# Attention heads: the four partial sums of probabilities are added up by TensorE inside the turn instead of by VectorE

### What does this kernel compute?

```python
scores = jnp.einsum('bhid,bhjd->bhij', q * scale, k)
probs = jax.nn.softmax(scores, axis=-1)
attn = jnp.einsum('bhij,bhjd->bihd', probs, v)
...
out = jnp.einsum('bthe,bthk,ekd->btd', mask_o, attn, Wo)
```

### Which lines change?

The two last additions of VectorE (`join`, `total`) and the tile `sums` go. The turn multiplies the four partial sums, two halves of `sum_d` and two of `sum_p`, with the column of ones and accumulates them in PSUM: four products where there was one, for each of 16 groups of queries. `sum_d` and `sum_p` have two buffers each, and the first addition of a block waits for the turn two blocks back.

```diff
--- before.py
+++ after.py
@@ -466,7 +466,7 @@
     FREED_BY = {0: "turn", 2: "q", 4: "k", 6: "turn", 8: "k", 10: "k", 12: "k", 14: "turn", 20: "q", 22: "turn", 24: "q", 28: "q"}
     V_AT = {1: 0, 2: 1, 3: 2, 9: 3, 10: 4, 17: 5, 18: 6, 25: 7, 26: 8}
     NV = 2 * E - 1
-    DADDS, PADDS = 5, 3
+    DADDS, PADDS = 3, 3
     P_SLOT = 4
     Z0 = 2
     ROW = 16 * (P // 32)
@@ -479,7 +479,7 @@
     v = [sb(f"v{s}", [P, NKT, DH]) for s in (0, 1)]
     pool_tmp = sb("pool_tmp", [P, QT * E * DH])
     probs = sb("probs", [P, STEPS, 2, QB])
-    sum_d, sum_p, sums = sb("sum_d", [P, 2, QB]), sb("sum_p", [P, 2, QB]), sb("sums", [P, QB])
+    sum_d, sum_p = [sb(f"sum_d{s}", [P, 2, QB]) for s in (0, 1)], [sb(f"sum_p{s}", [P, 2, QB]) for s in (0, 1)]
     o_t = sb("o_t", [P, QB])
     o_n = [sb(f"o_n{s}", [P, QT, DH]) for s in (0, 1)]
     m_parts = sb("m_parts", [P, NKT, NQB])
@@ -647,6 +647,7 @@
 
                 pe.wait_ge(o_copied, BEGUN + NQB * head.n + qb + 1)
                 pe.wait_ge(d_added, BEGUN + DADDS * (NQB * head.n + qb + 1))
+                pe.wait_ge(p_added, BEGUN + PADDS * (NQB * head.n + qb + 1))
                 for i in range(QT):
                     for g in range(P // 32):
                         rows, queries = slice(g * 32, (g + 1) * 32), slice(i * P + g * 32, i * P + (g + 1) * 32)
@@ -654,8 +655,10 @@
                 for i in range(QT):
                     for g in range(P // 32):
                         rows, queries = slice(g * 32, (g + 1) * 32), slice(i * P + g * 32, i * P + (g + 1) * 32)
-                        last = pe.matmul(turned_o[rows, i, DH:DH + 1], sums[:, queries], kept.ones[:, 0:1], start=True, stop=True,
-                                         tile_position=(0, g * 32))
+                        parts = [part[:, a, queries] for part in (sum_d[qb % 2], sum_p[qb % 2]) for a in (0, 1)]
+                        for k, part in enumerate(parts):
+                            last = pe.matmul(turned_o[rows, i, DH:DH + 1], part, kept.ones[:, 0:1],
+                                             start=k == 0, stop=k == len(parts) - 1, tile_position=(0, g * 32))
                 last.then_inc(o_turned, 1)
 
             def body(before, this, after):
@@ -799,17 +802,10 @@
 
                 dve.wait_ge(exp_done, BEGUN + NS * head.n + qb * STEPS + k + 2)
                 dve.wait_ge(d_added, BEGUN + DADDS * (NQB * head.n + qb) + k)
-                dve.tensor_tensor(sum_d[:], probs[:, 0] if k == 0 else sum_d[:], probs[:, k + 1], ALU.add).then_inc(d_added, 1)
-
-            def join(head, qb):
-                dve.wait_ge(d_added, BEGUN + DADDS * (NQB * head.n + qb) + 3)
-                dve.wait_ge(p_added, BEGUN + PADDS * (NQB * head.n + qb + 1))
-                dve.tensor_tensor(sum_d[:], sum_d[:], sum_p[:], ALU.add).then_inc(d_added, 1)
-
-            def total(head, qb):
-                dve.wait_ge(d_added, BEGUN + DADDS * (NQB * head.n + qb) + 4)
-                dve.wait_ge(o_turned, BEGUN + NQB * head.n + qb)
-                dve.tensor_tensor(sums[:], sum_d[:, 0, :], sum_d[:, 1, :], ALU.add).then_inc(d_added, 1)
+                if k == 0 and not (isinstance(head.n, int) and NQB * head.n + qb < 2):
+                    dve.wait_ge(o_turned, BEGUN + NQB * head.n + qb - 1)
+                into = sum_d[qb % 2]
+                dve.tensor_tensor(into[:], probs[:, 0] if k == 0 else into[:], probs[:, k + 1], ALU.add).then_inc(d_added, 1)
 
             def normalise(head, qb):
                 count = NQB * head.n + qb
@@ -832,12 +828,6 @@
                     head, qb = due(t, STEPS, before, this)
                     if head:
                         add(head, qb, 2)
-                    head, qb = due(t, STEPS + 2, before, this)
-                    if head:
-                        join(head, qb)
-                    head, qb = due(t, STEPS + 3, before, this)
-                    if head:
-                        total(head, qb)
                     if this and t == 1:
                         low_q(this, Q_AT[0], ps_x[:])
                     if after and t - 1 in K_AT:
@@ -889,9 +879,10 @@
                 count = PADDS * (NQB * head.n + qb)
                 pool.wait_ge(exp_done, BEGUN + NS * head.n + qb * STEPS + P_SLOT + k + 2)
                 pool.wait_ge(p_added, BEGUN + count + k)
-                if k == 0:
-                    pool.wait_ge(d_added, BEGUN + DADDS * (NQB * head.n + qb))
-                pool.tensor_tensor(sum_p[:], probs[:, P_SLOT] if k == 0 else sum_p[:], probs[:, P_SLOT + 1 + k], ALU.add).then_inc(p_added, 1)
+                if k == 0 and not (isinstance(head.n, int) and NQB * head.n + qb < 2):
+                    pool.wait_ge(o_turned, BEGUN + NQB * head.n + qb - 1)
+                into = sum_p[qb % 2]
+                pool.tensor_tensor(into[:], probs[:, P_SLOT] if k == 0 else into[:], probs[:, P_SLOT + 1 + k], ALU.add).then_inc(p_added, 1)
 
             def mix(head, qb, valued):
```

### What does the profiler show before the change?

One profiled execution on the slowest core, in us unless ns is written; L12 is line 12 of the kernel. 1 busy time (PEld: TensorE's weight loads), 2 busy tenths in 40 slices (PEclk: granted clock), 3 DMA queues, 4 the chain that ended last, 5 costly groups with the idle time before them and its releaser, 6 DMA issues. The chain is left out here.

```text
span 2869.7 us, 50289 instructions
## 1 busy us (share of the span) xinstructions
PE 2253.8 (79%) x17983; PEld 1183.4 (41%) x17983; DVE 1928.2 (67%) x2612; ACT 924.2 (32%) x1483; POOL 1485.3 (52%) x874
## 2 busy tenths in 40 slices
PE   6518999999999999999989999567818879875282
PEld 5303444444444444444444444343315744354171
DVE  3387888888888888888888788244644567245134
ACT  3303434434443444344334343221221200221151
POOL 1134777777877777788777775410127500021404
PEclk9958999999999999999999999778958989996596
DMA  1100000000000000000000000210032200002212
GB/s 53 39 8 1 1 1 1 2 1 1 2 1 1 12 27 1 1 1 2 1 1 2 1 1 10 82 51 3 0 64 67 48 7 0 9 2 78 67 49 71
DMA packets 105872, 55.33 MB, mean 19 GB/s; under 512 B 49409, under 2 KB 100287, under 8 KB 105663
## 3 DMA queue, kind: packets, MB, share of 16 engines
q1 hardware_dynamic: 103615, 48.26, 6.4%
q0 software_dynamic: 2048, 4.20, 0.5%
HBM read 27.13 MB, written 20.97 MB: 17 GB/s over the span
## 5 line engine op out<-in xcount | busy, mean ns | idle before, releaser
L736 ACT ACTIVATE attention_heads_probs<-attention_heads_ps_s 128x1024 f32<-128x1024 f32 x512 | 524.0, 1024 | 793.3 <-PE attention_heads_ps_s L631 789.4
L787 DVE TENSOR_REDUCE attention_heads_m_parts<-attention_heads_ps_mp 128x2 f32<-128x1024 f32 x512 | 623.9, 1219 | 195.9 <-PE attention_heads_ps_mp L613 194.1
L642 PE MATMUL attention_heads_ps_o<-attention_heads_probs,attention_heads_v 128*64 128x512 f32 x2048 | 504.7, 615 | 0.0
L630 PE MATMUL attention_heads_ps_s<-attention_heads_qhh,attention_heads_khl 128*128 128x512 f32 x1024 | 464.8, 454 | 0.5 <-ACT attention_heads_probs L736 0.5
L631 PE MATMUL attention_heads_ps_s<-attention_heads_qlm,attention_heads_kh 128*128 128x512 f32 x1024 | 411.6, 402 | 0.0
L894 POOL TENSOR_TENSOR attention_heads_sum_p<-attention_heads_sum_p,attention_heads_probs 128x1024 f32<-128x1024 f32 x128 | 355.5, 2777 | 13.0 <-ACT attention_heads_probs L736 1.1
L613 PE MATMUL attention_heads_ps_mp<-attention_heads_khl,attention_heads_qhh 64*128 64x512 f32 x512 | 260.5, 509 | 107.5 <-DVE attention_heads_m_parts L787 104.7
L908 POOL TENSOR_TENSOR attention_heads_pool_tmp<-attention_heads_o_n,keep_o 128x1280 f32<-128x1280 f32 x58 | 137.6, 2372 | 309.9 <-DVE attention_heads_o_n L820 309.9
L613 PEld LDWEIGHTS attention_heads_ps_mp<-attention_heads_khl,attention_heads_qhh 64*128 64x128 f32 x512 | 95.8, 187 | 448.1 <-DVE attention_heads_m_parts L787 347.5
L802 DVE TENSOR_TENSOR attention_heads_sum_d<-attention_heads_sum_d,attention_heads_probs 128x1024 f32<-128x1024 f32 x128 | 279.3, 2182 | 1.6
L613 PE MATMUL attention_heads_ps_mp<-attention_heads_kh,attention_heads_qhh 64*128 64x512 f32 x512 | 260.5, 509 | 0.0
(11 more groups left out here) (353 smaller groups left out, 3172.0 us busy)
## 6 DMA issues: line engine op xcount, KB each, us to landing
zo_dram<-big SPq DMA_DIRECT2D x8, 640.0 KB, 3.3
attention_output_zo_in<-zo_dram SPq DMA_DIRECT2D x16, 320.0 KB, 2.9
attention_heads_qlm<-attention_heads_m_rows SPq DMA_DIRECT2D x256, 0.5 KB
xs_dram<-route_tokens_zeros SPq DMA_DIRECT2D x1, 2560.0 KB
experts_x_in<-xs_dram SPq DMA_DIRECT2D x40, 64.0 KB, 1.8
ys_dram<-experts_y SPq DMA_DIRECT2D x40, 64.0 KB, 1.6
memory_attention_x_in<-L_attn_out_dram SPq DMA_DIRECT2D x16, 128.0 KB, 2.1
x_dram<-attention_inputs_x_n SPq DMA_DIRECT2D x16, 128.0 KB, 1.8
```

Of the source, the lines that this page charges most:

```text
L630: pe.matmul(ps_s[:, t % 2, a, :], khl[head.s][:, keys], qhh[:, block(qb)], start=True, stop=False)
L642: last = pe.matmul(ps_o[a * DH:(a + 1) * DH, :], v[head.s][:, 2 * j + a, :], probs[:, j, a, :], start=j == 0, stop=j == STEPS - 1)
L736: act.activation(probs[:, j], ps_s[:, t % 2], ACT.Exp).then_inc(exp_done, 1)
L787: dve.tensor_reduce(m_parts[:, q, 2 * half:2 * half + 2], ps_mp[:], AX.X, ALU.max).then_inc(mp_free, 1)
```

### What were the times without the change?

| | |
|---|---|
| time, median of three runs | 2867.92 us (2867.15 to 2876.66) |
| profiled execution's own time | 2871.4 us |
| its span | 2869.7 us |
| busy: TensorE products / weight loads | 2253.8 / 1183.4 us |
| busy: VectorE, ScalarE, GpSimd | 1928.2, 924.2, 1485.3 us |

### What was predicted before the run?

TensorE, running in order and idle mostly while waiting for VectorE, was taken to bound the kernel. 2868 - 78 (recovered waits) + 96 (more sum products) gave about 2885 us, range 2838 to 2965.

### Did it help?

New time over old: 1.0448, so slower.

The kernel became slower: 2999.53 us median of four runs (2992.31 to 3005.88) against 2869.39 us for the kernel before. The ratio is 1.0448, 95% interval 1.0415 to 1.0481. The profiled execution has a span of 3001.4 us, 131.7 us more than before.

What follows compares the result with a forecast made beforehand.

Steps and rivals of the forecast that it cites:

- What bounds the kernel: Where the change acts, TensorE runs in order; nearly all its steady-stretch idle time waits for VectorE, 1.67 us a block.
- 78 us were expected to be recovered: TensorE's waits behind VectorE's two dropped additions: 1.22 us a block recovered, 64 x 1.22 = 78 us.
- the price of a product in a turn: Turn's sum products go from 32 records at 9 ns to 128 at 14 ns: 1.5 us a block, 96 us more.
- the case of strict order: In the turn, a column group's products run strictly one after another, 36 ns: about 3066 us, held less likely.
- the prediction's own sum: Whole kernel: 2868 - 78 for recovered waits + 96 for more sum products, about 2885 us.
- The prediction's faster case: In the turn, column groups still overlap at 9 ns: 2868 - 78 + 56 = 2846 us; chance of faster 0.30.

### Why was the prediction wrong?

The main cause: a turn is the products that bring a block's output and sums back to rows of queries, once in each of 64 blocks. In it the four products of 32 queries, which fill one group of 32 columns of TensorE's array, stand behind each other in the program, and products of one group follow each other much more slowly than products of different groups (29 ns a record against 8.5 ns, as told below). The turn's sum products take 2.69 us instead of 0.47 us, 64 x 2.22 = 142 us over the stage, which is the stretch from the first to the last division by VectorE. With the loops exchanged, so that neighbouring products go to different column groups, the same 64 products took 1.25 us and the whole kernel was level with the kernel before (ratio 0.9999, 0.9965 to 1.0034) instead of 4.5% slower. A second cause is TensorE's clock, which falls to half behind the longer turns: about 52 us, an estimate worked out below.

Point by point:

- What bounds the kernel, TensorE with waits for VectorE, was right. The waits shrank: 78 us were expected to be recovered, and in the stage they fell by 77 us (113.1 to 35.7 us). That the two sizes agree so well is partly luck, as the same two additions dropped gave other sizes in other kernels: 31 us with the loops exchanged, and 86 us with only one of the four partial sums multiplied. In that last kernel the turn stayed as short as before, and it took 2754.82 us, 4.2% less than the kernel before. So the gain of dropping the additions was there.
- The term that was mis-sized is the price of a product in a turn. The trace lists each product as two records. The prediction read a pace of 9 ns a record from the kernel before, and estimated 14 ns for the new order, 96 us more in all. It was 19.8 ns and 142 us. The danger was seen, and the case of strict order was priced too, at 36 ns and about 3066 us, but held less likely. With all 16 products of a group behind each other the measured step was 29 ns in the mean, and 31 to 32 ns as long as the group stays. The change goes to another group after every four products, and lands in between: its trace lists records of `sum_p` and `sum_d` alternately, one group's last products beside the next group's first. The 9 ns of before were not the price of a product but the pace of four groups that overlapped: for each group they make 4 x 9 = 36 ns, and the 8.5 ns with the loops exchanged make 4 x 8.5 = 34 ns, near the 31 to 32 ns.
- That it is the group, and not the accumulation into one PSUM column, was shown by giving every product its own start and neighbouring products of a group different PSUM columns: the step was 29 ns, no shorter than in the change. Whether it is the weight load or the product that keeps the records of a group apart, and whether the array's columns or the 32 PSUM partitions that they write to, no run here separates.
- The Trainium skill (TensorE: Matmul & The Clock Gate, "Part 3: Packing small matmuls — row/col tiling") says that small products addressed to different 32x32 tiles of the array run concurrently. The trace agrees: 8.5 ns with neighbours in different groups, 29 ns in the same one. The same part of the Trainium skill says that a weight load is pulled ahead of running products when its row group does not conflict with theirs, or when it goes to the background weight buffer. Here all products use all rows, and with neighbours in different column groups loads of 0.11 us and products of 0.17 us start every 8.5 ns, so they do overlap; into which buffer the loads go, no run here shows.
- The step that was missing is the granted clock, which the prediction put at nothing without a reason. After the change it stands at half for 178 us of the stage, 74 us before; half of the difference, 52 us, is lost work by this estimate. What precedes it is 3.2 us of products with few columns, the output's and the sums' together. With half of the sum products moved behind the next step's scores and products with the values, at the same slow pace, the half clock fell to 33 us, and the kernel went from a ratio of 1.0448 to 1.0211. With 142 us in place of 96 us, and the 52 us added, the prediction's own sum would be 2868 - 78 + 142 + 52 = 2984 us; measured were 2999.53 us.
- The prediction's faster case, 2846 us if the records kept their 9 ns, was wrong as well: with the loops exchanged they started every 8.5 ns, and the kernel only drew level. There the waits of TensorE fell by 31 us and not by 77, as VectorE's remaining additions went from a mean of 2183 to 3210 ns. The timeline of that kernel shows them starting beside GpSimd's additions: start, duration, instruction.

```profile
1002.13 2.37 POOL L885 TENSOR_TENSOR attention_heads_sum_p<-attention_heads_probs 128x1024 f32<-128x1024 f32 x1
1002.19 3.40 DVE L808 TENSOR_TENSOR attention_heads_sum_d<-attention_heads_sum_d,attention_heads_probs 128x1024 f32<-128x1024 f32 x1
...
1020.15 1.20 DVE L808 TENSOR_TENSOR attention_heads_sum_d<-attention_heads_probs 128x1024 f32<-128x1024 f32 x1
```

The addition that starts just behind GpSimd's takes 3.40 us, about the 2.37 us of GpSimd's and the 1.20 us that one of this size takes by itself. The Trainium skill (SBUF — State Buffer, "SBUF: two separate sides") says that VectorE, in an instruction with two SBUF inputs, and GpSimd hold a shared pair of ports one at a time; these rows agree. So do whole traces. In the kernel before, the changed one and the one with the loops exchanged, 122, 123 and 126 of VectorE's 192 additions of probabilities into `sum_d` start with at least 0.15 us of an addition or multiplication by GpSimd still to run. They end 1.08 us after it in the mean; the others take 1.2 us. What differs is how much of GpSimd's instruction is left when they start, in the mean 1.15, 1.40 and 2.14 us. That it is this which keeps the reordered kernel from being faster was read from the traces; no run moved the additions apart.

Left open: in the two profiled executions 23 us of the 131.7 us lie outside the stretch from the first to the last division, 12 of them before the changed stage begins (its neighbour's last transposes start at 90.5 instead of 78.4 us, in code that the diff does not touch). Runs of one kernel lie up to 34 us apart (2866.06 to 2899.79 us), and the part outside is 1302 to 1330 us in the six profiles, with the loops exchanged at one end and with all products of a group behind each other at the other. So I do not count this to the change.

### What carries over to other kernels?

A pace read from small products that go round the column groups is the pace of the overlap, not the price of one; count how many products of the same group stand behind each other before multiplying by it. When one engine takes over another's work by many small products, put the loop over partial sums outside the loop over column groups, and look at the granted clock behind the run as well as at the run itself. Breaking a long run of narrow products with wide ones kept the clock up for longer here, worth about 2% at an unchanged number of products (ratio 1.0211 instead of 1.0448).

### What did the runs show that was not expected?

- The records of products with a single column (two for each product, 0.17 us each) start 29 ns apart when all products of a column group stand behind each other, and 8.5 ns apart when neighbours are in different groups.
- After the change the granted clock fell to half around the end of most turns, which are 3.2 us of narrow products: 45 of 46 times between 0.9 us before that end and 1.9 us after it, in the turn shown with TensorE busy all through the fall. Before the change it fell now and then too (74 us of the stage); with the waits and the long turn both gone it nearly never did (4 us).
- Taking work from VectorE made its remaining additions slower (2183 to 3210 ns) in one order of products and faster (1786 ns) in another kernel, by where they met GpSimd's instructions: those that start within one end about 1.08 us after it.
